# The edge stage of a graph network: run sums by a scan, the second bias as a row of ones, and a chunk spread over five rounds

**Profile.** One profiled execution on the slowest core, in us unless ns is written; L12 is line 12 of the kernel. 1 busy time (PEld: TensorE's weight loads), 2 busy tenths in 40 slices (PEclk: granted clock), 3 DMA queues, 4 the chain that ended last, 5 costly groups with the idle time before them and its releaser, 6 DMA issues. The chain is left out here.

```text
span 3568.0 us, 49697 instructions
## 1 busy us (share of the span) xinstructions
PE 2317.0 (65%) x12774; PEld 1810.8 (51%) x12774; DVE 2396.3 (67%) x5295; ACT 1383.8 (39%) x3737; POOL 2137.1 (60%) x1609
## 2 busy tenths in 40 slices
PE   0566676627888855877871888875433332798895
PEld 0466565614445444867761444445433331677663
DVE  3655566568999963222227999987477675788883
ACT  0222222214555502433431555540344443466662
POOL 2777777504666615765620666650788884288887
PEclk9765666659999987766765999999666665688986
DMA  2566667603444378999971344438977874887761
GB/s 59 155 182 181 179 184 193 185 11 107 113 111 111 101 187 202 281 271 272 288 235 34 99 112 111 111 85 216 202 205 184 202 194 126 194 199 180 182 162 33
DMA packets 200904, 574.22 MB, mean 161 GB/s; under 512 B 110035, under 2 KB 117428, under 8 KB 181626
## 3 DMA queue, kind: packets, MB, share of 16 engines
q1 hardware_dynamic: 109078, 509.46, 52.5%
q0 software_dynamic: 89600, 62.77, 8.9%
q10 hardware_dynamic: 2148, 1.08, 0.1%
HBM read 366.48 MB, written 211.20 MB: 162 GB/s over the span
## 5 line engine op out<-in xcount | busy, mean ns | idle before, releaser
L784 POOL DMA_INDIRECT out_rows<-aggr_out_row,aggr_index x400 | 537.3, 1343 | 372.3 <-issue 248.1
L806 DVE TENSOR_REDUCE aggr_part<-aggr_prod 125x96 f32<-125x768 f32 x400 | 585.6, 1464 | 0.1
L856 ACT ACTIVATE aggr_prod<-aggr_dst_v,aggr_alpha_c 125x96 f32<-125x96 f32 x1600 | 414.7, 342 | 395.2 <-PE aggr_dst_v L889 343.1
L454 POOL DMA_INDIRECT first_pairs<-in_x,first_index x400 | 484.8, 1212 | 134.8 <-issue 116.9
L886 PE MATMUL aggr_src_v<-all_w_heads,aggr_xT 96*125 96x384 f32 x800 | 338.2, 505 | 16.7 <-DMA aggr_xT<-pairT 16.7
L1399 POOL DMA_INDIRECT out<-edges_final,edges_index x200 | 295.8, 1479 | 76.7 <-issue 70.0
L1194 POOL DMA_INDIRECT nodes_src_row<-out_rows,nodes_index x200 | 286.1, 1430 | 73.7 <-issue 55.9
L1052 POOL DMA_INDIRECT second_row_edge<-out_rows,second_index x200 | 286.0, 1430 | 73.7 <-issue 55.3
L889 PE MATMUL aggr_dst_v<-all_w_heads,aggr_xT 96*125 96x384 f32 x800 | 325.5, 489 | 0.0
L875 PEld LDWEIGHTS aggr_sums<-aggr_part,aggr_same 125*125 125x125 f32 x800 | 117.4, 185 | 339.8 <-issue 213.7
L1220 PE MATMUL nodes_turned<-all_eye,nodes_row 125*96 125x125 f32 x400 | 84.3, 403 | 293.7 <-DMA nodes_row<-out_rows 290.9
(11 more groups left out here) (230 smaller groups left out, 5751.6 us busy)
## 6 DMA issues: line engine op xcount, KB each, us to landing
aggr_xT<-pairT SPq DMA_DIRECT2D x40, 937.5 KB
norm_row<-out_rows SPq DMA_DIRECT2D x40, 840.0 KB
aggr_dst_row<-in_dst SPq DMA_DIRECT2D x40, 610.4 KB
h0T<-first_normT_node SPq DMA_DIRECT2D x20, 937.5 KB, 8.8
pairT<-first_normT_edge SPq DMA_DIRECT2D x20, 937.5 KB, 13.2
second_resT_node<-h0T SPq DMA_DIRECT2D x20, 937.5 KB
second_resT_edge<-pairT SPq DMA_DIRECT2D x20, 937.5 KB
x1T<-second_resT_node SPq DMA_DIRECT2D x20, 937.5 KB, 18.9
```

The lines of the kernel that those rows point to most:

```text
L454: pool.indirect_dma_start(pairs[b][:, j, :], None, A["x"], bass.IndirectOffsetOnAxis(index[b][:, j:j + 1], 0)).then_inc(gathered[b], 16)
L784: pool.indirect_dma_start(K.out[l][:, :], bass.IndirectOffsetOnAxis(index[b][:, j:j + 1], 0), out_row[b][:, j, :], None, bounds_check=N - ...
L806: nc.vector.tensor_reduce(part[q][:, :], prod[q][:, :, :].rearrange("p k f -> p f k"), AX.X, ALU.add).then_inc(part_ready, 1)
L856: last = nc.scalar.activation(prod[q][:, H + h, :], dst_v[s][0:P, h * D:(h + 1) * D], ACT.Copy, scale=alpha[b][:, H + h, j:j + 1])
```

**Timings so far.**

| | before |
|---|---|
| median of three runs | 3572.3 us |
| profiled execution, its own time | 3570.08 us |
| span of its profile | 3568.0 us |
| busy share of the span: TensorE, VectorE, ScalarE, GpSimd | 65%, 67%, 39%, 60% |
| from 3200 to 3300 us (edge stage), per 100 us: TensorE, VectorE, ScalarE, GpSimd | 90.7, 84.2, 58.1, 83.6 us |
| DMA share and rate there | 0.79, 186 GB/s |

**Task.**

```python
x = x + _L0_gnn_ref(relu(layernorm(x)), edge_index, ...)   # two attention layers
h = jnp.maximum(_layernorm(x, axis=-1), 0.0)
# _L1_gnn_ref, 50000 nodes, 25000 edges sorted by dst, 96 features, 192 hidden:
m = h[src] + edge_attr
aggr = jax.ops.segment_sum(m, dst, num_segments=N_NODES)
hidden = jax.nn.relu(aggr @ W1 + b1)
mlp_out = hidden @ W2 + b2
out = (1.0 + eps[0]) * h + mlp_out
x = x + out
```

**Change tried.** The messages are transposed and summed along the edges by one scan per group of tiles; its factor compares the ids with the ids shifted by one. The second bias becomes a 97th row of the weights, against a row of ones in `hidden`. Two adds move from GpSimd to VectorE or fall away. A chunk's work is spread over five rounds instead of four; the back turn moves one round later and becomes a transpose into banks of its own; `msg` and `base_row` have four buffers. The loop's body holds four chunks.

```diff
-            load(K.w2[:, :, :], A["L1_gnn_W2"].rearrange("(k p) n -> p k n", k=2))
+            load(K.w2[0:D, :, :], A["L1_gnn_W2"].rearrange("(k p) n -> p k n", k=2))
+            load(K.w2[D:D + 1, 0, :], A["L1_gnn_b2"].rearrange("(a n) -> a n", a=1))
...
+        DEPTH, BUFFERS = 4, 4
...
+        def all_chunks(eng, body):
+            for c in range(2 * BUFFERS):
+                body(c, c % BUFFERS, c // BUFFERS)
+            with eng.Fori(2, CHUNKS // BUFFERS) as i:
+                for b in range(BUFFERS):
+                    body(i * BUFFERS + b, b, i)
+            for c in range(CHUNKS, CHUNKS + DEPTH):
+                body(c, c % BUFFERS, c // BUFFERS)
...
         @block.sync
...
+            def load_attr(c, b):
+                wait(sp, m_done, (c - 3) * NG)
                 sp.sem_inc(sp_go, 1)
                 dma_rows(sp, msg[b][:, :, :], attr[c], ea_in[b])
...
+            def load_dst(c, p):
+                wait(sp, go_ready, c - 1)
+                sp.sem_inc(sp_go, 1)
...
+                    sp.dma_start(dst_row[p][:, :],
+                                 bc(K.dst[bass.ds(c * EDGES_C - 1, EDGES_C + 1)].unsqueeze(0),
+                                    [D, EDGES_C + 1])).then_inc(dr_in[p], 16)
+
+            def body(c, b, i):
+                if on(c, 0):
+                    load(c, b % 2)
+                    load_attr(c, b)
+                if on(c, 1):
+                    load_dst(c - 1, (b - 1) % 2)
...
         @block.gpsimd
-                pool.tensor_tensor(flat(msg[b][:, :, :]), flat(norm[b][:, 0:ET, :]), flat(msg[b][:, :, :]),
-                                   ALU.add).then_inc(msg_ready, 1)
...
-                pool.tensor_tensor(base_row[b][:, :, :], ysum[b][:, ET:TILES, :],
-                                   bc(K.b2b[:, :].unsqueeze(1), [P, ET, D]), ALU.add).then_inc(base_half, 1)
...
         @block.tensor
+                        last = nc.tensor.transpose(back[k % 2][0:P, r * D:(r + 1) * D], resT[p][:, j * P:(j + 1) * P],
+                                                   K.eye[0:D, 0:D])
...
+            def turn_messages(c, b, q):
                 wait(pe, msg_ready, c + 1)
...
+                wait(pe, aggr_ready, c * NG + q)
+                for k in range(HG[q]):
+                    last = nc.tensor.transpose(msgT[0:D, k * P:(k + 1) * P], msg[b][:, AT[q] + k, :], K.eye[:, :])
+                last.then_inc(m_done, 1)
...
+                    nc.tensor.matmul(mp[k][0:P, r * D:(r + 1) * D], lhsT=hidden[0:D + 1, 0, j * P:(j + 1) * P],
+                                     rhs=K.w2[0:D + 1, 0, :], start=True, stop=False)
...
+            def body(c, b, i):
+                if on(c, 0):
+                    turn(c, b % 2, turns(b, i, 0))
+                if on(c, 1):
+                    turn_back(c - 1, (b - 1) % 2)
+                if on(c, 4):
+                    hide(c - 4, b % 2)
+                if on(c, 3):
+                    turn_messages(c - 3, (b - 3) % BUFFERS, 0)
+                if on(c, 4):
+                    mlp(c - 4, 0)
...
         @block.vector
+            def message(c, b, p, n):
...
+                nc.vector.tensor_tensor(flat(msg[b][:, :, :]), flat(norm[p][:, 0:ET, :]), flat(msg[b][:, :, :]),
+                                        ALU.add).then_inc(msg_ready, 1)
...
+            def follow(c, p, n):
+                wait(dve, dr_in[p], n * 16 + 16)
+                wait(dve, aggr_ready, c * NG)
+                nc.vector.tensor_tensor(go_on[:, :], dst_row[p][:, 1:EDGES_C + 1], dst_row[p][:, 0:EDGES_C],
+                                        ALU.is_equal).then_inc(go_ready, 1)
+
+            def sums(c, p, q):
...
+                nc.vector.tensor_tensor_scan(aggr[p][:, lo:hi], go_on[:, lo:hi], msgT[0:D, 0:hi - lo], before,
+                                             ALU.mult, ALU.add).then_inc(aggr_ready, 1)
...
             def body(c, b, i):
...
+                if on(c, 0):
+                    add_relu(c, p, turns(b, i, 0))
+                if on(c, 1):
+                    add_x(c - 1, o, turns(b, i, 1))
+                if on(c, 3):
+                    follow(c - 3, o, turns(b, i, 3))
+                    sums(c - 3, o, 0)
+                if on(c, 2):
+                    message(c - 2, (b - 2) % BUFFERS, p, i - 1 if b < 2 else i)
+                if on(c, 3):
+                    sums(c - 3, o, 1)
+                if on(c, 2):
+                    base(c - 2, (b - 2) % BUFFERS, p)
+                if on(c, 3):
+                    sums(c - 3, o, 2)
+                if on(c, 1):
+                    ln.factors(dve, c - 1)
+                if on(c, 4):
+                    finish(c - 4, b, p, turns(b, i, 4))
```

More of the change, by code:

```diff
@@ L1310, in third_edges @@
     HG = (TG, TG, ET - 2 * TG)
+    AT = (0, TG, 2 * TG)
+    NG = len(HG)
+    DEPTH, BUFFERS = 4, 4
     with Stage(nc, "edges") as st:
@@ L1317, in third_edges @@
         ln = Layernorm(nc, st, "ln")
[L1318 to L1321, removed]
+        msg = [sb(f"msg{k}", [P, ET, D]) for k in range(BUFFERS)]
+        base_row = [sb(f"base_row{k}", [P, ET, D]) for k in range(BUFFERS)]
+        dst_row = pair("dst_row", [D, EDGES_C + 1], i32)
+        go_on = sb("go_on", [D, EDGES_C])
         aggr = pair("aggr", [D, EDGES_C])
-        hidden = sb("hidden", [D, 2, EDGES_C])
@@ L1324, in third_edges @@
-        base_row = pair("base_row", [P, ET, D])
+        hidden = sb("hidden", [D + 1, 2, EDGES_C])
         final = pair("final", [P, ET, D])
         index = pair("index", [P, ET], i32)
-        turned = [bank("turned0"), bank("turned1")]
-        ap = [bank(f"ap{q}") for q in range(len(HG))]
+        turned, back = [bank("turned0"), bank("turned1")], [bank("back0"), bank("back1")]
+        msgT = bank("msgT")
         hp = [bank("hp0"), bank("hp1")]
         mp = [bank("mp0"), hp[1]]
-        row_in, res_in, x_in, ea_in, scattered = (sems(n) for n in ("row_in", "res_in", "x_in", "ea_in", "scattered"))
@@ L1332, in third_edges @@
[L1332 to L1337, removed]
@@ L1338, in third_edges @@
-        LAST = CHUNKS // 2 - 1
+        row_in, res_in, x_in, dr_in, scattered = (sems(n) for n in ("row_in", "res_in", "x_in", "dr_in", "scattered"))
+        ea_in = [sem(f"ea_in{k}") for k in range(BUFFERS)]
+        go_ready, t_done, t_evac, added, y_done, y_sum, msg_ready, m_done, aggr_ready = (
+            sem(n) for n in ("go_ready", "t_done", "t_evac", "added", "y_done", "y_sum", "msg_ready", "m_done", "aggr_ready"))
+        hp_done, hid_ready, mp_done, final_ready, blank, base_ready, pool_go, index_ready, sp_go = (
+            sem(n) for n in ("hp_done", "hid_ready", "mp_done", "final_ready", "blank", "base_ready", "pool_go",
+                             "index_ready", "sp_go"))
@@ L1339, in third_edges, with on, turns @@
         SRC_GROUPS = -(-ET // TG)
         block = st.enter_context(nc.Block())
+        def on(c, k):
+            return not isinstance(c, int) or 0 <= c - k < CHUNKS
+        def turns(b, i, k):
+            return i * 2 + (b - k) // 2
+        def all_chunks(eng, body):
[6 more added lines that the diff above has]
+                body(c, c % BUFFERS, c // BUFFERS)
@@ L1342, in _, with load @@
         @block.sync
         def _(sp):
-            def load(c, b):
+            def load(c, p):
                 wait(sp, t_done, (c - 1) * GROUPS)
                 sp.sem_inc(sp_go, 1)
-                dma_rows(sp, flat(row[b][:, 0:ET, :]), K.src_rows[c], row_in[b])
-                dma_rows(sp, flat(row[b][:, ET:TILES, :]), K.out_pairs[1][c], row_in[b])
+                dma_rows(sp, flat(row[p][:, 0:ET, :]), K.src_rows[c], row_in[p])
+                dma_rows(sp, flat(row[p][:, ET:TILES, :]), K.out_pairs[1][c], row_in[p])
@@ L1349, in load @@
                 wait(sp, y_done, (c - 1) * RGROUPS)
                 sp.sem_inc(sp_go, 1)
-                sp.dma_start(resT[b][:, :], K.pairT[1][c]).then_inc(res_in[b], 16)
+                sp.dma_start(resT[p][:, :], K.pairT[1][c]).then_inc(res_in[p], 16)
                 wait(sp, y_sum, (c - 1) * RGROUPS)
                 sp.sem_inc(sp_go, 1)
[L1354 to L1361, removed]
+                dma_rows(sp, flat(xrow[p][:, :, :]), K.raw_pairs[c], x_in[p])
@@ L1362, in load_edges @@
+            def load_attr(c, b):
+                wait(sp, m_done, (c - 3) * NG)
                 sp.sem_inc(sp_go, 1)
                 dma_rows(sp, msg[b][:, :, :], attr[c], ea_in[b])
-            def body(c, b, i):
[L1366 to L1371, removed]
+            def load_dst(c, p):
+                wait(sp, go_ready, c - 1)
+                sp.sem_inc(sp_go, 1)
+                if isinstance(c, int) and c == 0:
+                    sp.wait_ge(blank, 2)
+                    sp.dma_start(dst_row[p][:, 1:EDGES_C + 1],
+                                 bc(K.dst_rows[0].unsqueeze(0), [D, EDGES_C])).then_inc(dr_in[p], 16)
+                else:
+                    sp.dma_start(dst_row[p][:, :],
```

(220 more changed lines are left out.)

65 lines of the change are left out of this document (15 added, 50 removed).

**Predicted.** SyncE's load loop was taken to bound the edge stage: about 11 us from add to go_on, 12.0 us resT landing and 1 us issue make 24 us a chunk, as before; hence 3565 us, range 3500 to 3630.

**Outcome.** Run time went up by 1.4%.

| | before | after |
|---|---|---|
| median | 3572.0 us (10 runs) | 3622.7 us (9 runs) |
| ratio to before, 95% interval | | 1.0142 [1.0123, 1.0161] |
| from the edge stage's first load to the end of the span (profiled executions) | 3568.0 - 3020.15 = 547.9 us | 3625.1 - 3018.71 = 606.4 us |
| one chunk in the even part | 23.8 us | 26.6 us |

The kernel became 1.4% slower, and all of it lies in the edge stage: in the profiled executions the stage grew by 58.5 us, the whole span by 57.1 us. The first profile of the changed kernel came from a disturbed execution (3687.9 us), so its rows here come from a second one of the same kernel, whose span is 3625.1 us; ratios leave disturbed executions out.

What follows compares the result with a forecast made beforehand.

Steps and rivals of the forecast that it cites:

- That the loads become a loop: Edge stage: SyncE stops at chunk c-1's ids until VectorE's go_on of chunk c-3; only then do row and resT start.
- The length of this loop: Edge stage: about 11 us from add to go_on, then 12.0 us for resT plus 1 us issue: 24 us a chunk.
- Engine sums of 19 to 20 us: Edge stage: by engine sums alone a chunk would need about 19 to 20 us, giving a time near 3500 us.
- Less work on TensorE: Edge stage: the back turn, 132.1 us, becomes a transpose of half the pieces, about 3.3 us a chunk less.
- Fill and drain: Edge stage's ends: no SyncE stop in the first three rounds and one round more at the end were let cancel.

**Why the prediction was wrong.**

The prediction was 3565 us, about no change; measured were 3622.7 us, a ratio of 1.0142 [1.0123, 1.0161]. That lies inside the stated 3500 to 3630 us and within 2% of before, but it is a clear slowdown, and the sum that led to 3565 us has none.

**Main cause.** The new order of the round, not more work, made the kernel slower: a chunk takes 26.6 us instead of 23.8, and 20 times 2.8 us is 56 us, about the measured loss (50.7 us between the medians, 58.5 us in the edge stage of the profiled executions). Two loops run through this order, closed chains in which each engine's step waits for another's in the same round, and both are longer than the old round. The first goes through SyncE: it stops in mid-round until VectorE has made go_on, then issues the ids and behind them row of the very next round. The second goes through VectorE: its sums, which empty the banks of the back turns, stand behind the add into resT, which waits for the evacuation in the same round. With only SyncE's ids loaded one round later a chunk took 25.6 us (1.0086 of before); with only VectorE's sums moved ahead of the add 25.9 us (1.011); with both 22.7 us, 0.9964 [0.9938, 0.999] of before: the same work, a little faster than before. Which part of the first loop costs was asked with the second one cut: with the stop kept as a bare wait, and the ids out of row's way, a chunk took 23.5 us, so the ids ahead of row cost 2.3 us and the stop itself 0.8 us.

**That the loads become a loop: right.** The prediction named SyncE's stop and said that row and resT then start only in mid-round. The trace shows it: go_on ends at 3307.43, the ids are issued at 3307.66, the last part of row at 3310.12, and it lands at 3317.25, where TensorE waits for it.

**The length of this loop: the step that failed.** The prediction took 13 us from go_on to the next add, from the landing of resT (12.0 us before, plus 1 us of issue). It is not resT that ends this wait (the add's idle time is put down to ScalarE's evacuation alone, 85.2 us over the stage) but row, and row must also be turned and evacuated first: 2.7 us of issue, 7.1 us of landing and 5.5 us of turning and evacuation, 15.4 us from 3307.43 to 3322.79. From the add to the end of go_on it took about 11 us; measured were 12.2 us, to 3335.0 in the next round, in which VectorE waited 0.89 and 0.39 us for back turns that run slower after TensorE's own wait. Together 27.6 us in this round against the 24 us of the forecast.

**The second loop: put at nothing.** The prediction checked the order of SyncE and not that of VectorE against TensorE's two banks. That loop alone gives 25.6 us a chunk, so the kernel became slower (1.0086 of before) even when SyncE no longer stopped in mid-round.

**Engine sums of 19 to 20 us: about right as sums, but not what ends a round.** TensorE, the busiest engine, was busy for 270.22 / 13 = 20.8 us a chunk in the changed kernel and 252.00 / 13 = 19.4 us with both loops cut, where a chunk still took 22.7 us. There a third loop is left: TensorE waits 2.6 us a round for VectorE's first scan, which stands behind sums, statistics, the add and go_on.

**Less work on TensorE: about right in size, worth nothing here.** The back turns fell from 132.1 to 77.4 us over the stage, 2.7 us a chunk (to 54.5 us, 3.9 us a chunk, with both loops cut), against the 3.3 us that were forecast. The wait ahead of them grew from 36.7 to 57.2 us, and that ahead of the add into resT from 12.8 to 85.2 us.

**Fill and drain: they cancel, as assumed.** Before, 547.9 - 20 x 23.8 = 72 us of the stage lie outside the even rounds; after, 606.4 - 20 x 26.6 = 74 us.

The Trainium skill (DMA: Bandwidth & Descriptors, section Two DMAs through the same engine are not ordered) says that within one queue of one DMA engine descriptors start in order. The trace agrees as far as it goes: with VectorE's sums first and 469 KB of ids ahead of row, row landed 6.9 us after its last part was issued (mean of the 12 rounds that wait for it); with the ids behind row it took 5.6 us (mean of 6 rounds), and a chunk became 2.3 us shorter.

**What to carry to other kernels.**

When a chunk is spread over more rounds, walk each engine's fixed order once around and ask of every wait in which round it is released: a wait that is released in the same round can tie the engines into a loop, and its length (issue, landing, turn, evacuation, add) is to be summed before any work that falls away is counted. Two loops of nearly the same length hide each other, so undoing one part at a time shows little; undo both before a cause is dismissed. On an in-order load queue, put the load that is needed last behind those that the next round waits for, and ask for it one round later if its buffer is freed only in mid-round.

**What the runs showed of the hardware.**

A small VectorE sum waited for GpSimd. The sum of 125x20 elements in the statistics took 1885 ns in the edge stage before, beside GpSimd's adds, and 193 ns in the node stage; after, with these adds gone from GpSimd, it takes 194 ns. Groups of instructions, first of before, then of after (busy us, mean ns):
```profile
L323 DVE TENSOR_TENSOR edges_ln_msum<-edges_ln_half 125x20 f32<-125x20 f32 x20 | 37.7, 1885 | 0.7
...
L323 DVE TENSOR_TENSOR nodes_ln_msum<-nodes_ln_half 125x20 f32<-125x20 f32 x1 | 0.2, 193 | 0.0
```
```profile
L324 DVE TENSOR_TENSOR edges_ln_msum<-edges_ln_half 125x20 f32<-125x20 f32 x20 | 3.9, 194 | 0.7
```
The trace of the kernel before shows what it waited for: in 16 of the 20 chunks the sum ends 0.05 to 0.07 us behind the end of GpSimd's second add, and in the other four, the first ones, where no add runs beside it, it takes 0.19 us. One of the 16, start and length in us:
```profile
3251.95 2.21 POOL L1381 TENSOR_TENSOR edges_msg<-edges_norm,edges_msg 125x960 f32<-125x960 f32 x1
...
3254.07 2.31 DVE L323 TENSOR_TENSOR edges_ln_msum<-edges_ln_half 125x20 f32<-125x20 f32 x1
...
3254.12 2.21 POOL L1388 TENSOR_TENSOR edges_base_row<-edges_ysum,all_b2b 125x960 f32<-125x960 f32 x1
```
In several chunks the sum starts during the first add and takes 2.9 us, longer than one add of 2.2 us: it then also sits out the second add, which follows at once. The Trainium skill (SBUF — State Buffer, section SBUF: two separate sides) says that a VectorE operation with two SBUF inputs and a GpSimd operation that reads SBUF share a port pair as an exclusive lock, held for the whole instruction. The trace agrees, with the sum's end 0.05 to 0.07 us behind the add's. No run takes these adds away and nothing else.

The scan takes 1248 ns for 96x500 elements with one input in PSUM, so three of them need 3.2 us a chunk, against 3.4 us for the ten run sums that they replace.
